# A CTR tower kernel: the embedding fields in a PSUM bank, the start's loads and work in another order

**Trace summary.** One profiled execution on the slowest core, in us unless ns is written; L12 is line 12 of the kernel. 1 busy time (PEld: TensorE's weight loads), 2 busy tenths in 40 slices (PEclk: granted clock), 3 DMA queues, 4 the chain that ended last, 5 costly groups with the idle time before them and its releaser, 6 DMA issues.

```text
span 159.1 us, 3332 instructions
## 1 busy us (share of the span) xinstructions
PE 149.3 (94%) x1300; PEld 139.2 (88%) x1300; DVE 92.0 (58%) x281; ACT 74.3 (47%) x163; POOL 92.8 (58%) x95
## 2 busy tenths in 40 slices
PE   6789999998999999949999999999999899999984
PEld 5779985455999999949999999999999799999982
DVE  6993378987985999999029349400870970000020
ACT  3567425326266973202769302447910226791032
POOL 3777777787877777778777778777774000000000
PEclk9999999999999999999999999999999999999999
DMA  5965281001010111000110110010010000000000
GB/s 110 392 124 103 29 273 14 11 8 19 12 14 10 19 14 16 13 12 9 17 12 12 17 12 12 9 20 12 12 17 12 0 0 4 0 0 4 0 0 1
DMA packets 8048, 5.48 MB, mean 34 GB/s; under 512 B 5033, under 2 KB 7521, under 8 KB 7906
## 3 DMA queue, kind: packets, MB, share of 16 engines
q1 hardware_dynamic: 5218, 3.84, 7.9%
q0 software_dynamic: 2816, 1.45, 7.4%
HBM read 5.27 MB, written 0.00 MB: 33 GB/s over the span
## 4 chain that ended last, share of the span: by engine, by line
PE 86%; DVE 8%; issue 3%; ACT 2%; DVEq 0%
PE ring_ps L847 31%; PE z_ps L874 26%; PE z_ps L789 4%; PE h_ps L926 4%; PE ring_ps L758 4%; PE h_ps L939 3%; DVE mom L517 3%; PE h_ps L774 3%; PE ring_ps L824 3%; DVE coef L683 2%; PE ring_ps L939 1%; PE z_ps L948 1%; PE ring_ps L746 1%; PE z_ps L774 1%; PE h_ps L824 1%
## 5 line engine op out<-in xcount | busy, mean ns | idle before, releaser
L345 POOL DMA_INDIRECT rows_sb<-in_tbl_dram,ids_sb x88 | 92.0, 1046 | 28.1 <-issue 26.5
L847 PE MATMUL ring_ps<-diag,feat 128*109 128x108 f32 x512 | 51.7, 260 | 2.8 <-issue 2.8
L847 PEld LDWEIGHTS ring_ps<-diag,feat 128*109 128x109 f32 x512 | 50.3, 176 | 3.8 <-issue 3.8
L613 DVE TENSOR_TENSOR feat<-feat 128x728 f32<-128x728 f32 x32 | 28.3, 909 | 0.4
L362 ACT COPY mom<-ring_ps 109x448 f32<-109x448 f32 x32 | 17.0, 530 | 18.5 <-PE ring_ps L847 18.1
L874 PE MATMUL z_ps<-mom,coef_x 91*128 91x128 f32 x208 | 23.9, 275 | 0.0
L874 PEld LDWEIGHTS z_ps<-mom,coef_x 91*128 91x128 f32 x208 | 23.5, 192 | 0.0
L574 DVE STREAM_TRANSPOSE feat<-rows_sb 128x416 f32<-128x416 f32 (+2 forms) x12 | 7.3, 645 | 26.9 <-DMA rows_sb<-in_tbl_dram,ids_sb 26.7
L599 DVE TENSOR_TENSOR diag<-feat,mask 128x416 f32<-128x416 f32 x32 | 17.7, 584 | 0.1
L626 DVE TENSOR_TENSOR h_sb<-h_ps,dense_h 128x512 f32<-128x512 f32 (+1 forms) x5 | 2.9, 580 | 22.9 <-PE h_ps L926 22.9
L363 ACT COPY mom<-ring_ps 64x416 f32<-64x416 f32 x32 | 15.9, 498 | 0.2
(11 more groups left out here) (105 smaller groups left out, 149.0 us busy)
## 6 DMA issues: line engine op xcount, KB each, us to landing
feat<-in_L_rec_W_dram SPq DMA_DIRECT2D x1, 1664.0 KB, 7.0
rows_sb<-in_tbl_dram,ids_sb POOLq DMA_INDIRECT x88, 2.4
wt<-in_W_top_dram SPq DMA_DIRECT2D x2, 512.0 KB
diag<-in_tbl_dram SPq DMA_DIRECT2D x4, 125.0 KB
w_sb<-in_L_rec_W_dram SPq DMA_DIRECT2D x1, 338.0 KB, 7.1
stack<-in_dense_ctx_dram SPq DMA_DIRECT2D x4, 32.0 KB
wt1d<-in_W_top_dram SPq DMA_DIRECT2D x4, 8.0 KB
wt1d<-in_b_top_dram SPq DMA_DIRECT2D x4, 0.5 KB
```

The source lines that it names most:

```text
L345: nc.gpsimd.indirect_dma_start(rows_sb[:, t, f * K:(f + 1) * K], None, tables[f], bass.IndirectOffsetOnAxis(ap=ids_sb[:, t, f:f + 1], axis ...
L613: nc.vector.tensor_tensor(dst, one.unsqueeze(2).to_broadcast([P, CHUNK, ND, C]), two, ALU.mult).then_inc(s_pairs[c], 1)
L847: last = nc.tensor.matmul(into[0:ROWS, b, 0:COLS * QUADS], feat[:, t % 2, c, s, 0:ROWS], diag[:, t % 2, s].rearrange("p l q -> p (l q)"), ...
```

**Old kernel.**

| | before |
|---|---|
| time, median of 3 runs (lowest to highest) | 161.88 us (161.43 to 161.96) |
| time of the profiled execution | 161.51 us |
| its span in the profile | 159.1 us |
| TensorE (PE) busy | 149.3 us (94%) |
| VectorE (DVE) busy | 92.0 us (58%) |
| ScalarE (ACT) busy | 74.3 us (47%) |
| GpSimd (POOL) busy | 92.8 us (58%) |
| granted TensorE clock | full in all slices |
| chain of waits | PE 86%, DVE 8%, issue 3%, ACT 2% |

**Computes.**

```python
e = jnp.stack([tbl_0[ids[:, 0]], ..., tbl_25[ids[:, 25]]], axis=1)        # (512, 26, 32)
x1 = einsum('bik,bjk,hij->bhk', e, e, W1) + b1[None, :, None]             # W1 (128, 26, 26)
x2 = einsum('bik,bjk,hij->bhk', x1, e, W2) + b2[None, :, None]            # W2 (128, 128, 26)
z = sum(concatenate([x1, x2], axis=1), axis=-1)                           # (512, 256)
h = concatenate([z, dense_ctx], axis=1)                                   # dense_ctx (512, 16)
h = maximum(h @ W_top1 + b_top1, 0)                                       # W_top1 (272, 512)
h = maximum(h @ W_top2 + b_top2, 0)                                       # W_top2 (512, 256)
y = h @ W_top3                                                            # (512, 1)
```

**Change tried.** The two PSUM banks for z become one, and the other becomes `fields_ps`. The transposes write the fields there, from where they are copied to `feat`; `diag_of`, `repeat_of` and one operand of `products_of` read them there. The sync engine's loads have a new order: small tables, the dense columns (once, spread by ScalarE instead of loaded four times), their weights, then w2, w1 and the rest. TensorE does the small tables and the dense part ahead of the transposes of w2. For t = 0 and c = 0 ScalarE writes the blocks of `diag` (`place_fields`), and it clears four buffers in VectorE's place. The adds of `other` come in another order and go through three banks, and some `turn` and `other` matmuls move between the moments of the first tile. The core of the diff:

```diff
-        z_ps = [bank(f"z{n + 1}_ps") for n in range(2)]
+        z_ps = bank("z_ps")
+
+        fields_ps = bank("fields_ps")
+        fields = fields_ps[:, 0:C * BL].rearrange("p (f b) -> p f b", f=C)
...
-        other_ps = [*h_ps, *h_ps, h_ps[0], h_ps[1], h_ps[0], *z_ps, h_ps[1]]
...
+        other_ps = [*h_ps, z_ps]
...
+        early_ps = [z_ps, fields_ps, *h_ps]
+        turn_ps = ring[2:4] + [*h_ps, z_ps, h_ps[0]] + [h_ps[1], h_ps[0], *ring[0:2]] + [*ring[2:4], *h_ps, ring[0]]
...
+                for j, f in enumerate(HOT):
+                    sp.dma_start(tab[0:TP, j, :], tables[f].rearrange("(p w) k -> p (w k)", p=TP)).then_inc(s_tab, 16)
+                sp.dma_start(dense_in[:, :, :], dense_ctx.rearrange("(t p) f -> p t f", p=P)).then_inc(s_dense, 16)
+                for m in range(MID1):
+                    sp.dma_start(wt1d[m * K:m * K + DENSE, :],
+                                 w_top1[2 * P:2 * P + DENSE, m * P:(m + 1) * P]).then_inc(s_wt1d, 16)
+                    sp.dma_start(wt1d[m * K + DENSE:m * K + DENSE + 1, :],
+                                 b_top1[m * P:(m + 1) * P].rearrange("(a n) -> a n", a=1)).then_inc(s_wt1d, 16)
                 sp.dma_start(w2_nat, w2).then_inc(s_w2, 16)
                 sp.dma_start(w1_sb[:, :, :], w1).then_inc(s_w1, 16)
                 sp.dma_start(bias_in[:, 0:1], b1.rearrange("(p a) -> p a", a=1)).then_inc(s_w1, 16)
                 sp.dma_start(bias_in[:, 1:2], b2.rearrange("(p a) -> p a", a=1)).then_inc(s_w1, 16)
-                for j, f in enumerate(HOT):
-                    sp.dma_start(tab[0:TP, j, :], tables[f].rearrange("(p w) k -> p (w k)", p=TP)).then_inc(s_tab, 16)
-                sp.wait_ge(s_ones, 1)
-                for m in range(1, MID1):
-                    sp.dma_start(dense_sb[:, :, m, 0:DENSE],
-                                 dense_ctx.rearrange("(t p) f -> p t f", p=P)).then_inc(s_dense, 16)
-                sp.dma_start(dense_sb[:, :, 0, 0:DENSE], dense_ctx.rearrange("(t p) f -> p t f", p=P)).then_inc(s_dense, 16)
-                for m in range(MID1):
-                    sp.dma_start(wt1d[m * K:m * K + DENSE, :],
-                                 w_top1[2 * P:2 * P + DENSE, m * P:(m + 1) * P]).then_inc(s_top, 16)
-                    sp.dma_start(wt1d[m * K + DENSE:m * K + DENSE + 1, :],
-                                 b_top1[m * P:(m + 1) * P].rearrange("(a n) -> a n", a=1)).then_inc(s_top, 16)
...
+            for ap in (cross_l[:, :, :], bsum[:, :], mom_l[:, :, :], feat[:, 0, :, :, PAIRS:LIN]):
+                last = nc.scalar.memzero(ap)
+            last.then_inc(s_clear, 1)
...
+            def place_fields():
+
+
+                act.wait_ge(s_mask, 3)
+                act.wait_ge(s_placed, 1)
+                for q in range(QUADS):
+                    last = nc.scalar.mul(diag[:, 0, :, 0:C, q], feat[:, 0, 0, :, LIN:ROWS], mask[:, q:q + 1])
+                last.then_inc(s_diag[0], CHUNKS)
...
-                               ring[n % 4][:, 0:(f1 - f0) * P]).then_inc(s_w2T, 1)
+                nc.scalar.copy(low[:, j, :], early_ps[j][:, :]).then_inc(s_low, 1)
+            act.wait_ge(s_ones, 1)
+            act.wait_ge(s_dense, 16)
+            nc.scalar.copy(dense_sb[:, :, :, 0:DENSE],
+                           dense_in[:, :, :].unsqueeze(2).to_broadcast([P, TILES, MID1, DENSE])).then_inc(s_spread, 1)
+            act.wait_ge(s_dense_pe, 1)
+
+            nc.scalar.copy(denseT[:, :, :].rearrange("d t (b q) -> d t q b", q=QUADS),
+                           z_ps[:, :].rearrange("d (t q b) -> d t q b", t=TILES, q=QUADS)).then_inc(s_denseT, 1)
+            copy_picked(0)
+            act.wait_ge(s_dense_h_pe, 1)
+            for m in range(MID1):
+                nc.scalar.copy(dense_h[:, m].rearrange("p t b -> p (t b)"), early_ps[m][:, :]).then_inc(s_dense_h, 1)
+            copy_picked(1)
...
+                if n == OWN_HALF - 1:
+                    place_fields()
+            copy_turned(0, FIRST)
...
                 nc.vector.tensor_copy(ids_h[:, h], ids_i[:, h]).then_inc(s_pick_c, 1)
-            nc.vector.memset(cross_l[:, :, :], 0.0)
-            nc.vector.memset(bsum[:, :], 0.0)
-            nc.vector.memset(mom_l[:, :, :], 0.0)
...
+            choose(0)
...
+            choose(1)
...
+            choose(2)
...
+            choose(3)
...
+                if t == 0 and c == 0:
+
+                    dve.wait_ge(s_w2T, BANKS_W2T)
                 if t == 1 and c == 0:
 
...
                     dve.wait_ge(s_mom_pe, GROUPS * (t - 1))
+                if c == 1 or t >= 1:
+
+                    if t >= 1:
+                        dve.wait_ge(s_diag[1 - c], CHUNKS * (t + c))
+                    dve.wait_ge(s_pairs[1 - c], CHUNKS * (t + c))
                 dve.wait_ge(s_rows[t][c], 16 * GOT[c])
                 for f0, f1 in RUNS[c]:
-                    last = nc.vector.transpose(feat[:, t % 2, c, :, LIN + f0:LIN + f1].rearrange("p b f -> p f b"),
+                    last = nc.vector.transpose(fields_ps[:, f0 * BL:f1 * BL],
                                                rows_sb[:, t, (c * C + f0) * K:(c * C + f1) * K])
                 last.then_inc(s_fieldsT, 1)
-
-            def picked_of(t):
-
-                if t == 0:
-                    dve.wait_ge(s_picked, NH)
-                for j in range(0, NH, 2):
-                    i0, i1 = HOT[j] - C, HOT[j + 1] - C
-                    last = nc.vector.tensor_copy(feat[:, t % 2, 1, :, LIN + i0:LIN + i1 + 1:i1 - i0],
-                                                 picked[:, j:j + 2, t, :].rearrange("p j b -> p b j"))
-                last.then_inc(s_fieldsT, 1)
+                if c == 1:
+                    if t == 0:
+                        dve.wait_ge(s_picked, NH)
+                    for j in range(0, NH, 2):
+                        i0, i1 = HOT[j] - C, HOT[j + 1] - C
+                        last = nc.vector.tensor_copy(fields[:, i0:i1 + 1:i1 - i0, :], picked[:, j:j + 2, t, :])
+                    last.then_inc(s_fieldsT, 1)
+                dve.wait_ge(s_fieldsT, 3 * t + 1 + 2 * c)
+                last = nc.vector.tensor_copy(feat[:, t % 2, c, :, LIN:ROWS], fields.rearrange("p f b -> p b f"))
+                if t == 0 and c == 0:
+                    last.then_inc(s_placed, 1)
...
-                dve.wait_ge(s_fieldsT, 3 * t + 1 + 2 * c)
                 nc.vector.tensor_copy(feat[:, t % 2, c, :, ROWS:ROWS + WRAP],
-                                      feat[:, t % 2, c, :, LIN:LIN + WRAP]).then_inc(s_wrap, 1)
+                                      fields[:, 0:WRAP, :].rearrange("p f b -> p b f")).then_inc(s_wrap, 1)
 
             def diag_of(t, c, g):
 
-                if g == 0:
-                    dve.wait_ge(s_fieldsT, 3 * t + 1 + 2 * c)
                 bs = slice(g * CHUNK, (g + 1) * CHUNK)
                 nc.vector.tensor_tensor(
                     diag[:, t % 2, bs, COL[c]:COL[c] + C, :],
-                    feat[:, t % 2, c, bs, LIN:ROWS].unsqueeze(3).to_broadcast([P, CHUNK, C, QUADS]),
+                    fields[:, :, bs].rearrange("p f b -> p b f").unsqueeze(3).to_broadcast([P, CHUNK, C, QUADS]),
...
                 bs = slice(g * CHUNK, (g + 1) * CHUNK)
-                one = feat[:, t % 2, c, bs, LIN:ROWS]
-                two = bass.AP(one.tensor, one.offset, [list(one.ap[0]), [RS, CHUNK], [1, ND], [1, C]])
+                one = fields[:, :, bs].rearrange("p f b -> p b f")
+                at = feat[:, t % 2, c, bs, LIN:ROWS]
+                two = bass.AP(at.tensor, at.offset, [list(at.ap[0]), [RS, CHUNK], [1, ND], [1, C]])
                 dst = feat[:, t % 2, c, bs, 0:PAIRS].rearrange("p b (d i) -> p b d i", d=ND)
                 nc.vector.tensor_tensor(dst, one.unsqueeze(2).to_broadcast([P, CHUNK, ND, C]), two,
                                         ALU.mult).then_inc(s_pairs[c], 1)
...
                 for g in range(CHUNKS):
-                    diag_of(t, 0, g)
+                    if t >= 1:
+                        diag_of(t, 0, g)
                     products_of(t, 0, g)
-                    if t == 0:
-                        choose(g)
+                if t == 0:
+                    for n in range(OTHER_HALF):
+                        add_other(n)
                 fields_of(t, 1)
-                picked_of(t)
                 for g in range(CHUNKS):
                     diag_of(t, 1, g)
+                if t == 0:
+                    for n in range(OTHER_HALF, 2 * OTHER_HALF):
+                        add_other(n)
                 repeat_of(t, 1)
                 for g in range(CHUNKS):
                     products_of(t, 1, g)
-                    if t == 0 and g >= 1:
-                        for n in ADDS_BESIDE[g]:
-                            add_other(n)
...
                 fs = own_banks[n]
                 pe.wait_ge(s_w2T, max(min(BANKS_W2T, BANKS_W2T - 2 + n), fs[-1] // PER_BANK + 1))
+                if n < 4:
+
+                    pe.wait_ge(s_picked, n + 1)
+                if n == 0:
...
```

(135 more changed lines are left out.)

101 lines of the change are left out of this document (44 added, 57 removed).

**Estimate beforehand.** TensorE was taken to bound the kernel, with only its waits to be won: 161.9 - 2.2 (before the second tile) - 0.65 (before the last) + 0.6 (start) = 159.7 us, range 157.8 to 162.3.

**After the run.** New time over old: 0.9926, so faster.

The changed kernel took 160.7 us (median of 20 executions, 159.32 to 162.49); the kernel before, beside it on the same chips, took 161.81 us. The ratio is 0.9926, 95% interval 0.9900 to 0.9951: faster by 0.7%. In a control of five executions on another chip the ratio was 0.9879 (0.9844 to 0.9913). The profiled execution is a slow one of the twenty, 162.49 us with a span of 160.7 us; this is why its span is longer than the one before.

A forecast was written before the change was run, and what follows sets the result against it.

The forecast's parts named there:

- the start plus 0.6 us: TensorE's start: 2 to 3 us lost and perhaps 0.6 more, against 1.25 us and small gaps won; net 0.6 us longer.
- the wait behind w1: In the start, w1 comes near 15 us and the second pick waits for VectorE's work on it: 2 to 3 us lost.
- 1.25 us won from the wait for w2: At the start, TensorE's wait for w2 before its transposes, 1.25 us, was counted as winnable.
- the 2.17 us before the second tile: TensorE's 2.17 us wait between first and second tile: nearly all goes; VectorE's adds and fold end about 2 us earlier.
- the 0.65 us before the last tile: TensorE's 0.65 us wait before the last tile goes, as most of the gathers' stretch goes with one operand from PSUM.
- two more copies a tile at 0.45 us: Two added copies per tile, about 0.45 us each, take back part of the gain from ScalarE making the first blocks.
- The rival: Gathers stay stretched, added copies follow the last gather, last tile begins 0.4 us later: 162.3 us; chance of slower overall 0.14.

**Why the prediction was right in its direction and half wrong in its size.**

**The main cause of the outcome.** The gain is 1.1 to 1.9 us. Of it 1 us lies in the last of the four tiles (from the second tile's start to the end 88.05 us instead of 89.01) and 0.5 us outside the span, while all up to the second tile came out about even. It came out even because two things cancel. With the new order of work and without two waits in the start the second tile begins at 67.1 us, 3.0 us earlier than before (70.1); but two loads hold TensorE's start up by about as much. This was measured with both waits cut: with TensorE's one-hot matmuls fed from a constant instead of the small tables, and VectorE's choosing put ahead of its work on w1, the kernel took 157.0 us, 0.968 of the kernel before, where the changed kernel took 160.3 to 160.8 us, 0.988 to 0.993 of it. So the held-up start costs 3.3 to 3.8 us, more than the whole gain.

**The forecast: the start plus 0.6 us.** This is the term that was mis-sized. The prediction had the wait behind w1 at 2 to 3 us (2.9 us in the first profile, w1's last bias at 16.7 us where 15 was forecast for w1), but in the profiles with the new order of loads TensorE was also idle 1.2 to 3.5 us for the small tables, which landed at 8.2 to 9.4 us, and that wait had no term. Nor had the clock: behind a wait of 2.9 us the granted clock went to 0.50, the 1.2 GHz level, and four matmuls took 2.86 us instead of 1.98; in a second profile of the same kernel it fell behind the 3.5 us wait for the tables and they took 3.78 us. Against this the forecast set 1.25 us won from the wait for w2, but that wait was not on the chain: before the change the chain led through VectorE's work until 10.3 us, and TensorE, after the wait for w2, waited 0.33 us more for VectorE. By an estimate the end of the first tile's contraction came 1.5 to 2 us later than before, instead of 0.6: in the median execution of a second job the second tile begins at about 70.5 us (158.5 us of span less the 88.05) behind 0.4 us of wait, so the contraction ends near 70.1 us, against 67.9 before, and the kernel before was itself 0.7 us longer in span in that job than in its profile.

**Two chains, one hidden by the other.** Cutting only one of the waits gave no gain that can be measured: 160.2 us with the choosing early, 160.2 to 163.8 us without the wait for the tables, and 157.0 us with both cut. A wait named by the profile is worth its length only if no other chain ends close behind it. Here, where the tables came late, VectorE's second choose had ended 1.2 us before TensorE asked for it (18.3 and 19.5 us); where they came early, TensorE waited 2.9 us for it.

**The forecast: of the 2.17 us before the second tile nearly all goes, as the adds and the fold end 2 us earlier with ScalarE's first blocks.** The wait fell to 0.41 and 0.67 us in the two profiles, but not for this reason. The fold ended at 62.2 and 63.3 us, where it ended at 61.4 before: VectorE wasn't earlier, TensorE came later (it ended the first tile's contraction at 71.1 and 72.0 us, and at 67.9 before). In all three profiles the second tile begins 0.8 us after VectorE begins the second clique's blocks. That the number of this term came true, with the start's, is in part luck: the same late start that cost more than forecast also hid the wait. ScalarE's blocks are worth their price all the same: with them given back to VectorE the kernel took 162.9 us, 2.1 to 2.6 us more, and 1 us more than the kernel before. But they aren't paid out at that wait, which was 0.59 us without them as well. In the new order TensorE's first tile hangs on VectorE's blocks and adds, so VectorE's length counts ahead of the first tile: 21.0 us from the coefficient matmuls to the first moments instead of 19.2.

**The forecast: the 0.65 us before the last tile goes, as gathers are no longer stretched by VectorE's second SBUF operand.** The wait went and the gathers became shorter, but the wait would have gone without the PSUM operand. The 88 gathers took 83.8 us instead of 92.0; with the operands back in SBUF 89.4 us, with gathers of 1.27 to 1.41 us beside VectorE's blocks and products. The Trainium skill, page "SBUF — State Buffer", section "Who interferes with whom", states that a VectorE instruction with at most one SBUF input, outside its two-port modes, doesn't contend with GpSimd; the gathers of 0.94 us beside the products that read PSUM agree. But with the operands back in SBUF the last tile had no wait either: the last gather was issued at 118.2 us, 2.6 us earlier than before the change, the first of the last blocks stood near 122.6 us and all of them at 124.1 us, and TensorE came at 125.9 us. Which part of the change brought these 2.6 us wasn't separated. The relief would be needed with the faster start, by an estimate: with both waits cut the last tile begins at 121.0 us, 1.6 us before 122.6.

**The forecast: two more copies a tile at 0.45 us.** They took 0.59 us each, 4.7 us in all. The transposes into PSUM paid 2.6 us of it back (4.7 us instead of 7.3 in all; 128x416 in 0.62 us instead of 1.03).

**The rival, gathers still stretched, the copies behind the last of them and 162.3 us,** didn't come: the last gather was issued at 112.5 us, 14 us before TensorE began the last tile.

**Left open.** The time exceeds the span by 1.8 us after the change in every execution, by 2.2 to 2.5 us before it. That is about 0.5 us of the gain, and the forecast had no term for it. Three more loads of the dense columns, which give the sync queue its old 5218 packets, left it at 1.8 us. What of the change makes it isn't known.

**What to carry to other kernels.**

When a load is put behind others "by order of use", ask when its last and smallest part lands, and what stands behind it on another engine: here 0.5 KB of bias behind 2 MB held VectorE until 16.7 us, and through it TensorE; with the biases ahead of them VectorE waited for w1 until 15.5 us. Where two loads feed one start, list the times at which each chain ends before pricing one of them, and cut both in one experiment. An order of loads and the order of the engine that uses them are one change: the old order of loads under the new order of work cost over 6 us.

**What the runs showed of the hardware.**

A wait of TensorE in the start could cost more than its length. Four one-hot matmuls of 512 columns took 1.98 us at the full granted clock, after waits of 0.8, 1.2, 1.6, 1.7 and 1.9 us. After waits of 2.0, 2.1, 2.3, 2.9, 3.5, 4.0 and 8.8 us the granted clock was at 0.50 for all or a part of them, and they took 2.86 to 3.78 us.

A 0.5 KB load took 6.9 to 9.2 us to land when it was issued right behind w2 and w1, and 2.3 and 3.8 us when the two biases were issued ahead of them. The Trainium skill, page "DMA: Bandwidth & Descriptors", section "Queues, rings and completion order", states that on each DMA engine descriptors are consumed in ring order; these biases, and the tables that took 9.6 us behind w2 and w1, agree with it.

GpSimd's gathers took 0.94 us beside VectorE's products with one operand in PSUM and 1.34 and 1.65 us, near 98 us before the change, beside those with both in SBUF, while the products took 906 and 909 ns.

The time lay 2.2 to 2.5 us above the span in the kernel before and 1.8 us in the changed one, in every job: a comparison of spans alone would have missed half a microsecond.
